# The entry of a fused decoder's first attention: order of context, score and value work on TensorE, with filler matmuls in the waits

### Which function is being tuned?

```python
def attn(query, Wq, Wk, Wv, Wp, bp):                    # layer 0, query = layernorm(x)
    q = einsum('bnd,hde->bhne', query, Wq) * scale
    k = einsum('bmd,hde->bhme', query, Wk)
    v = einsum('bmd,hde->bhme', query, Wv)
    attn = softmax(einsum('bhne,bhme->bhnm', q, k))
    out = einsum('bhnm,bhme->bnhe', attn, v)
    ...
    return dot(out, Wp) + bp

def xattn(x, latents, mask, ...):                       # x = ctx_768, latents = layernorm(x)
    xn = layernorm(x, ln_x_g, ln_x_b)
    kv = concatenate([xn @ Wkv.T, ln @ Wlkv.T], axis=1) # k, v of the context and of the latents
    kn = rmsnorm(k, kn_g)
    ...

x = x + attn(layernorm(x), ...)
x = x + xattn(ctx_768, layernorm(x), mask, ...)
x = x + ffn(layernorm(x), ...)      # 8 experts
x = x + attn1(layernorm(x), ...)
x = x + xattn1(layernorm(x), ctx_768, ...)
x = x + ffn1(layernorm(x), ...)     # 16 experts
```

### What was edited?

The order of work in the first attention's entry is changed on three engines. On TensorE the first keep_clock has 12 matmuls instead of 10, four more stand behind the transposes of x and three behind the context transposes, which now come ahead of project(0). Context keys, scores(0) and project(1) are issued ahead of the wait for the value weights and of the first two value products, and project(2) ahead of the last two. ScalarE and VectorE take the same steps in an order that fits: the context copy ahead of the first high part, the value copies behind the first exponentials and maxima.

```diff
--- before.py
+++ after.py
@@ -579,21 +579,23 @@
                 last.then_inc(S["x_knT"], 1)
 
             pe.wait_ge(S["ones"], 1)
-            keep_clock(0, 10)
+            keep_clock(0, 12)
             pe.wait_ge(loaded["start"], 16)
             front("a", 7)
+            keep_clock(0, 4)
+            context_turn()
+            keep_clock(0, 3)
             project(0)
-            context_turn()
-            pe.wait_ge(S["a_wv_in"], 16)
-            values(0, 3)
-            values(1, 4)
             pe.wait_ge(loaded["xw"], 16)
             context_keys()
             scores(0)
             project(1)
+            pe.wait_ge(S["a_wv_in"], 16)
+            values(0, 3)
+            values(1, 4)
+            project(2)
             values(2, 3)
             values(3, 4)
-            project(2)
             context_values()
             scores(1)
             context_keys_turn()
@@ -979,17 +981,16 @@
                 act.wait_ge(S["a_o"], p + 1)
                 A(OTA[:, p * N:(p + 1) * N], pb(5, 0, N), ACT.Copy).then_inc(S["a_on"], 1)
 
-            high(0)
             act.wait_ge(loaded["xw"], 16)
             act.wait_ge(S["x_cnT"], 1)
             A(CXT[0:DC, :], pb(5, 0, M, slice(0, DC)), ACT.Identity, scale=col("xw", "gcol", 0, 1, slice(0, DC)),
               bias=col("xw", "gcol", 1, 2, slice(0, DC))).then_inc(S["x_cxt"], 1)
+            high(0)
 
             def copy_values(u):
                 act.wait_ge(S["a_v"], u + 1)
                 A(VA[:, u * 512:(u + 1) * 512], pb(3), ACT.Copy).then_inc(S["a_vc_act"], 1)
 
-            copy_values(0)
             act.wait_ge(S["x_k"], 1)
             A(SQC[:, :], pb(5), ACT.Square).then_inc(S["x_sq"], 1)
             act.wait_ge(S["x_vt"], 1)
@@ -999,13 +1000,14 @@
                     high(p + 1)
                 exps(2 * p)
                 if p == 0:
-                    copy_values(2)
+                    copy_values(0)
                 if p == 1:
                     act.wait_ge(S["x_knT"], 1)
                     A(KXH[:, 0:M], pb(5), ACT.Copy, scale=col("xw", "gcol", 6, 7)).then_inc(S["x_khc"], 1)
                 exps(2 * p + 1)
                 if p == 0:
                     high(2)
+                    copy_values(2)
 
                     act.wait_ge(S["x_vo"], 1)
                     for hd in range(HX):
@@ -1267,8 +1269,6 @@
                 dve.wait_ge(S["a_v"], u + 1)
                 V.tensor_copy(VA[:, u * 512:(u + 1) * 512], pb(4)).then_inc(S["a_vc_dve"], 1)
 
-            copy_values(1)
-
             dve.wait_ge(S["x_sq"], 1)
             o.did(V.reduce_sum(SS[:, 0:8], SQC[:, :].rearrange("p (n e) -> p n e", e=EX), AX.X))
             o.wait()
@@ -1278,14 +1278,17 @@
                     low(p + 1)
                 maximum(2 * p)
                 if p == 0:
+                    maximum(1)
                     low(1)
+                    copy_values(1)
                     dve.wait_ge(S["x_rr"], 1)
                     V.tensor_tensor(KN[:, 0:M].rearrange("p (n e) -> p n e", e=EX), pb(5).rearrange("p (n e) -> p n e", e=EX),
                                     RR[:, 0:8].rearrange("p (n o) -> p n o", o=1).broadcast_to([P, 8, EX]),
                                     ALU.mult).then_inc(S["x_kn"], 1)
-                maximum(2 * p + 1)
                 if p == 0:
                     copy_values(3)
+                else:
+                    maximum(2 * p + 1)
                 if p >= 1:
                     copy_probs(p - 1)
                 invert_sums(2 * p)
```

### Where does the old version spend its time?

How to read it: one execution, slowest core, us unless ns; L and a number is a source line. 1 busy time by engine, 2 the same in 40 slices (tenths; PEclk the granted TensorE clock), 3 DMA queues, 4 the chain that set the end, 5 groups by cost and what they waited for, 6 DMA issues and landing times.

```text
span 189.3 us, 3348 instructions; the slowest of 8 cores (186.4 to 189.3 us)
## 1 busy us (share of the span) xinstructions
PE 173.0 (91%) x1198; PEld 122.8 (65%) x1198; DVE 108.5 (57%) x303; ACT 103.7 (55%) x247; POOL 77.4 (41%) x145
## 2 busy tenths in 40 slices
PE   7489999999999889999999979898999998899992
PEld 2246676677665546966999656446655554599992
DVE  1514675676823385376975745399978111477665
ACT  2342797666752445455975645664675873373340
POOL 2301377666672389802950111299940000123330
PEclk9957999999999999999999999999999999999999
DMA  5999999100000000000000150000000000000000
GB/s 98 216 427 319 283 350 319 55 29 0 0 0 3 0 0 0 3 0 0 3 0 2 24 213 3 0 0 0 3 0 0 0 3 0 0 0 3 2 0 28
DMA packets 2563, 11.31 MB, mean 60 GB/s; under 512 B 274, under 2 KB 787, under 8 KB 1780
## 3 DMA queue, kind: packets, MB, share of 16 engines
q1 hardware_dynamic: 2548, 11.11, 18.4%
HBM read 10.98 MB, written 0.13 MB: 59 GB/s over the span
## 4 chain that ended last, share of the span: by engine, by line
PE 66%; DVE 13%; ACT 7%; POOL 5%; DMA 5%; issue 2%; SPq 1%; DVEq 0%
PE PP L235 61%; DMA a_wv<-in_wv 5%; DVE e_max L1572 3%; POOL a_probs L391 3%; PE PP L509 2%; DVE a_negmax L1250 2%; ACT a_probs L968 2%; PE PP L654 2%; ACT e_probsT L1173 1%; POOL rstd L354 1%; PE PP L458 1%; DVE pack_start L1402 1%; DVE bn_parts L1202 1%; DVE x_normed L1215 1%; DVE a_probsT L1257 1%
## 5 line engine op out<-in xcount | busy, mean ns | idle before, releaser
L354 POOL TENSOR_TENSOR rstd<-var_eps,minus_half 128x2 f32<-128x2 f32 (+1 forms) x7 | 5.3, 753 | 56.7 <-DVE var_eps L1199 51.1
L235 PE MATMUL PP<-ones_for_clock 128*128 128x512 bf16 x86 | 23.2, 409 | 1.3 <-POOL ones_for_clock L376 1.3
L1173 ACT ACTIVATE e_probsT<-PP 128x512 f32<-128x512 f32 x32 | 17.8, 600 | 7.7 <-PE PP L235 7.4
L1572 DVE TENSOR_REDUCE e_max<-PP 128x2 f32<-128x1024 f32 x16 | 19.0, 1220 | 1.8 <-PE PP L235 1.7
L391 POOL TENSOR_SCALAR a_probs<-a_probs,a_recip 128x256 f32<-128x256 f32 x32 | 15.0, 487 | 11.3 <-DVE a_recip L1262 11.2
L968 ACT ACTIVATE a_probs<-PP,a_negmax 128x256 f32<-128x256 f32 x32 | 14.8, 473 | 7.9 <-DVE a_negmax L1250 7.9
L1402 DVE SCALAR_TENSOR_TENSOR pack_start<-PP,router,pack_start 128x128 f32<-128x128 f32 x50 | 14.3, 344 | 5.1 <-PE PP L235 5.0
L235 PEld LDWEIGHTS PP<-ones_for_clock 128*128 128x128 bf16 x86 | 8.2, 103 | 12.3 <-issue 5.1
L235 PEld LDWEIGHTS PP<-e_q_with_max,e_k_stacked 128*128 128x128 f32 x64 | 9.2, 188 | 6.6 <-issue 3.7
L235 PE MATMUL PP<-e_q_with_max,e_k_stacked 128*128 128x256 f32 x64 | 13.0, 309 | 0.2 <-ACT e_probsT L1173 0.2
L443 POOL TENSOR_TENSOR hidden<-silu,up 128x256 f32<-128x256 f32 x9 | 6.7, 740 | 14.3 <-ACT silu L1090 14.3
(11 more groups left out here) (252 smaller groups left out, 445.7 us busy)
## 6 DMA issues: line engine op xcount, KB each, us to landing
c_w<-in_w SPq DMA_DIRECT2D x2, 1024.0 KB, 13.4
pack_fw<-in_fw SPq DMA_DIRECT2D x1, 1104.0 KB, 30.1
f_gate<-in_fg SPq DMA_DIRECT2D x1, 1088.0 KB, 21.9
f_up<-in_fu SPq DMA_DIRECT2D x1, 1088.0 KB, 5.2
pack_cw<-in_cw SPq DMA_DIRECT2D x1, 1028.0 KB, 17.7
pack_ew<-in_ew SPq DMA_DIRECT2D x1, 838.0 KB, 20.5
a_wqk<-in_wqk SPq DMA_DIRECT2D x1, 768.0 KB, 10.0
pack_aw<-in_aw SPq DMA_DIRECT2D x1, 768.0 KB, 11.4
```

The costliest lines, as they stand in the source:

```text
L235: return mm_(o, l, r, start=first, stop=last)
L354: nc.gpsimd.tensor_tensor(dst, src, halves[:, 0:src.shape[1]], ALU.pow).then_inc(done, 1)
L1173: A(PTE[k][:, 2 * j * N:(2 * j + 2) * N], pb(turned_bank(u)), ACT.Exp, scale=1.0 / math.sqrt(EY)).then_inc(S["e_exp"], 1)
L1572: V.tensor_reduce(ME[g % 2][:, :].rearrange("p (t j) -> p t j", j=JY)[:, :, j:j + 1], PP[k % 2][:, :].rearrange("p (t m) -> p t m", m=M), ...
```

### How long did it take before?

| | us |
|---|---|
| time, median of 3 (lowest to highest) | 191.35 (191.34 to 193.34) |
| profiled execution's own time | 191.29 |
| span of its slowest core | 189.3 |
| spans of the eight cores | 186.4 to 189.3 |
| TensorE busy on the slowest core | 173.0 (91%) |
| VectorE, ScalarE, GpSimd busy | 108.5, 103.7, 77.4 |

### What was expected?

Slower cores were taken as bound by TensorE at half clock in the entry. Slowest core 189.3 minus about 2.2 gives a span of 187.1 and a time near 189.1 us, range 188.2 to 191.8.

### Did it help?

The edit saved 1.0% of the run time.

| | before | after |
|---|---|---|
| median, us | 191.7 (191.34 to 193.34, 4 runs) | 189.3 (189.09 to 190.78, 4 runs) |
| ratio | | 0.990, 95% interval 0.986 to 0.994 |
| profiled execution's time, us | 191.29 | 189.09 |
| spans of the eight cores, us | 186.4 to 189.3 | 185.6 to 187.2 |
| cores whose mean clock in some stretch between 9 and 17 us is 0.70 or less | 5 | 0 |

The account below looks back on a forecast made before the run.

Parts of the forecast that it names:

- core 0 gains 2.6 us up to the context values, and a slowest span of 187.1 follows: First attention's entry, TensorE: context values start near 19.4 instead of 22.05 on core 0; slowest span falls from 189.3.
- The price: Entry, TensorE: project(0) starts near 9.7 us instead of 8.62, behind the context transposes and three filler matmuls.
- The loss forecast behind that: ScalarE and VectorE: value copies between the maxima and the exponentials may eat a few tenths of a us.
- The sum: TensorE from project(0) to the context values: 1.1, 1.9, 0.9, 1.0, 1.0 and two times 1.9, together 9.7 us.
- The stretch from project(0) to the context values: Entry, TensorE: projections, context keys, scores and value products take 9.7 us, from near 9.7 to near 19.4.
- The pair of value products: Entry, TensorE: each of two pairs takes 1.9 us, half of the 3.78 at half clock.
- Nothing gained on a core that kept its clock: Entry, core 2: the context values start no earlier, against 2.6 us earlier on core 0.
- The way to the other side: Clock loss at 70 to 80 us, or still at the entry, keeps the slowest core near 189; kernel takes 191.8.

### Why was the prediction right, and where a step was off?

- Main cause. The kernel became 1.0% faster because TensorE keeps its 2.4 GHz through the entry on all eight cores, and the slowest core sets the time. In the kernel before, a core that fell to 1.2 GHz reached the context values at 22.05 us and one that kept its clock at 19.12, with the same idle time in the two waits for weights (2.37 and 2.40 us); what follows takes 167.3 us on both. With nothing but the nine additional matmuls on constants, all orders as before, the kernel ran at 0.989 (0.982 to 0.996) of the kernel before on another chip, from three executions; with the new order alone it ran at 1.004 (0.999 to 1.009). The changed kernel with and without the nine matmuls took 196.31 and 197.36 us there (medians of ten executions each). That they save the clock is shown in every trace; how much of the 1.0% on the first chip is theirs was not measured on that chip. Before, five of eight cores had a granted clock of 0.50 to 0.70 in a stretch between 9 and 17 us; with the nine matmuls none had, in any of the five traces of kernels that have them; without them, in the new order, five and six cores had (in the first of these traces a sixth ran at half speed by its matmuls' durations). The Trainium skill's page "TensorE: Matmul & The Clock Gate", Part 1, has the array at 1.2 GHz when it has been idle and at 2.4 GHz when busy; the profile agrees, with granted clocks of 0.50 and 1.00. That filler work in the waits keeps the upper level is what the runs here show.
- The step "core 0 gains 2.6 us up to the context values, and a slowest span of 187.1 follows" had the right end. Which cores get their weights late differs by execution, so the latest core is the one to compare: it went from 22.05 to 19.87, 2.2 us, and the slowest span from 189.3 to 187.2 (core 0 itself went to 18.46). The time forecast of 189.1 us stands beside 189.3.
- The price was put rightly: project(0), forecast at 9.7 us instead of 8.62, started at 9.14 to 9.92. On the cores that had kept their clock this cost little, because it takes the place of a wait: core 4 starts project(0) at 9.47 instead of 7.60, but had then waited 1.25 us for the value weights, and now reaches the context values at 18.47 instead of 18.63. Over the three cores that had kept their clock the mean start of the context values was 19.00 us; over all eight it is 19.07 now.
- The loss forecast behind that was named wrongly. The prediction gave a few tenths to small copies on ScalarE and VectorE. They cost nothing visible: from the context values to the end a core takes 167.2 to 167.4 us after the change, as it did before it. What four cores paid was a wait for the context weights, of 0.71, 0.73, 0.88 and 1.23 us of idle TensorE before the context keys: the value weights come after them in the queue, so waiting for the value weights first had hidden this transfer, and moving their products back uncovers it. On the slowest core the weights landed at 10.71 us and the context keys started at 11.66, behind ScalarE's copy of the context. That the few tenths taken off for the copies brought the sum to the measured span is luck.
- The sum had terms that were too large, which hid that. The stretch from project(0) to the context values was put at 9.7 us; on the core without a wait it took 9.00 (9.24 to 18.24). The pair of value products was put at 1.9 us, while the next matmul starts 1.7 us behind its first. On the slowest core, with its wait, it took 9.95 (9.92 to 19.87), so the errors nearly cancelled.
- "Nothing gained on a core that kept its clock" was roughly right. The fastest span went from 186.4 to 185.6 us, because its core reaches the context values sooner, at 18.24 us; it doesn't set the time.
- Part of the change that was given no separate worth in the prediction: the new order. On the one chip where both were traced, once each, the latest core reaches the context values at 20.43 us with it and at 20.87 with the nine matmuls alone, and the means over the cores are the same (19.47 and 19.51). In time it can't be resolved: 0.995 (0.990 to 1.000) for the changed kernel and 0.989 (0.982 to 0.996) for the matmuls alone. The 19.87 us of the first chip was not set beside the matmuls alone on that chip, so what the order gives there stays open.
- The way to the other side, a later loss of the clock that the change leaves as it is, was real. Core 4 of the kernel before fell at 70 to 76 us, took 3.1 us longer than the others from the context values on, and ended at 189.0. A core of the changed kernel on another chip (0.50 from 74 to 76 us) and one of the kernel with the nine matmuls alone (0.50 from 72 to 76 us) fell in the same part. One of the changed kernel's four executions on the first chip took 190.78 us, with two cores at 188.9 and lower mean clocks; it was not traced, but such a fall would account for it.

### What carries over to other kernels?

Look at the clock of every core before reading waits on one of them: two cores with the same 2.4 us of waiting for weights came out of the entry 2.9 us apart, because one of them fell to 1.2 GHz, and nine matmuls on constants kept every core at 2.4 GHz there. Reordering work to shorten a wait did not save the clock by itself: without the matmuls on constants the latest core reached the context values at 23.23 and 23.80 us, against 20.43 with them. Subtracting one point of the timeline from the end of the span, core by core, shows whether a change acts before that point or behind it. And when the work behind a late transfer is put off, ask which transfer becomes the first one waited for.

### What did the runs show of the hardware that was not expected?

The length of one wait does not decide whether the clock falls. In a run of the changed kernel on another chip a core idled 1.74 us for the context keys and stayed at 1.00; in the kernel before, core 0 idled 1.69 us ahead of project(0) and fell. That core of the changed kernel:

```profile
11.91 1.13 PE L235 MATMUL PP<-pack_xw,b_ctxT 96*128 96x128 f32 x8 [1.74 <-ACT b_ctxT L986]
```

In the second layer of the kernel before, cores 4 and 2 have the same wait, 0.85 and 0.86 us, after the same matmuls (eight on constants, 1.89 us in all), and only core 4 falls behind it. Core 4, then core 2, timelines:

```profile
68.02 0.85 PE L654 MATMUL PP<-pack_start,b_probs 128*128 128x128 f32 x6 [0.85 <-ACT b_probs L1041]
```

```profile
68.50 0.85 PE L654 MATMUL PP<-pack_start,b_probs 128*128 128x128 f32 x6 [0.86 <-ACT b_probs L1041]
```

and core 4's windows behind it:

```profile
66.00:70.00 4.00, 3.15 (x17) 1.77 (x16) 2.52 (x5) 2.44 (x5) 3.75 (x7) 1.00 0.00 0
70.00:72.00 2.00, 2.00 (x11) 1.43 (x9) 1.26 (x3) 0.10 (x1) 1.84 (x5) 0.61 0.00 0
72.00:74.00 2.00, 2.00 (x6) 1.37 (x6) 0.60 (x1) 1.26 (x3) 1.92 (x5) 0.50 0.00 0
```

What decides between the two was not tried and stays open.

The chips differ too. On the first of the two others the granted clock of all cores fell part of the way again and again, on most of them first between 15 and 30 us, in each of the four kernels traced there, and the kernel before took 196.6 instead of 191.7 us. The windows of core 6 there (the changed kernel with the value products put back):

```profile
15.00:17.00 2.00, 2.00 (x7) 0.91 (x5) 1.00 (x3) 1.41 (x6) 1.01 (x1) 0.97 0.96 332
17.00:20.00 3.00, 3.00 (x22) 2.49 (x23) 2.26 (x6) 2.10 (x8) 1.12 (x3) 0.81 1.00 344
```

The granted clock is 0.81 over a stretch in which TensorE is busy throughout, as it is in the stretch before, so this fall does not come from a wait of TensorE there; cores 0 to 3 have 0.81 over the whole of 20 to 30 us in the same trace. The Trainium skill's page "TensorE: Matmul & The Clock Gate", in the warning on the peak-current limiter in Part 1, has a third level of 13/16 when three or more cores of a die run dense matmuls; the 0.81 of this row agrees with that figure, but no run here varied the number of cores, and on the chip of the first comparison the traces of the kernel before and of the changed one, on the same eight cores, show no such fall.
